# A decoder layer on one core: taking the identity products out of TensorE's lulls in the first seven iterations

**Trace summary.** The page is one execution under the profiler, slowest core; times in us unless marked ns, Lnnn a source line. Parts: engine busy times, 40 slices in busy tenths (PEclk is TensorE's granted clock), DMA queues, the critical chain, the costliest instruction groups (busy, mean ns, idle before and its releaser), DMA issues.

```text
span 892.5 us, 17287 instructions
## 1 busy us (share of the span) xinstructions
PE 630.9 (71%) x6178; PEld 438.2 (49%) x6178; DVE 572.9 (64%) x1586; ACT 494.2 (55%) x857; POOL 345.6 (39%) x502
## 2 busy tenths in 40 slices
PE   3767767677777778787878787878786756588710
PEld 2544343434444455555564646455544444478710
DVE  4657677676857676767677766767745362555447
ACT  1453645354545666666667666665656544366537
POOL 4302041322223344444444536353533252534457
PEclk9998988787878989898989898989887795699965
DMA  5830240202030505050414232332320523488564
GB/s 118 285 135 26 85 149 21 67 10 74 1 129 1 188 2 192 20 174 30 165 42 152 65 129 74 121 112 82 115 77 11 168 79 110 151 316 294 196 183 117
DMA packets 63557, 99.69 MB, mean 112 GB/s; under 512 B 5897, under 2 KB 54161, under 8 KB 57457
## 3 DMA queue, kind: packets, MB, share of 16 engines
q1 hardware_dynamic: 58928, 89.01, 30.4%
q0 software_dynamic: 4544, 9.58, 3.0%
HBM read 58.79 MB, written 38.99 MB: 110 GB/s over the span
## 4 chain that ended last, share of the span: by engine, by line
PE 38%; DVE 30%; ACT 9%; issue 9%; DMA 7%; POOL 3%; SPq 2%; DVEq 0%; POOLq 0%; ACTq 0%
PE U L1756 7%; DVE nmx L1148 5%; PE Y L1546 5%; DVE x_nmx L1249 4%; DMA xg<-rows_dram 4%; PE R L1731 4%; PE X L1642 2%; ACT x_probs L999 2%; PE R L1480 2%; PE U L1654 2%; PE Y L1573 2%; PE R L1509 2%; PE X L1624 1%; PE X L1605 1%; PE R L1516 1%
## 5 line engine op out<-in xcount | busy, mean ns | idle before, releaser
L1148 DVE TENSOR_REDUCE nmx<-R 128x4 f32<-128x1024 f32 x128 | 156.2, 1220 | 82.0 <-PE R L1480 81.9
L965 ACT ACTIVATE probs<-R 128x1024 f32<-128x1024 f32 x128 | 131.2, 1025 | 25.7 <-PE R L1509 24.5
L903 POOL DMA_INDIRECT y_dram<-y_rows,xg x78 | 76.1, 975 | 89.1 <-DVE y_rows L1347 75.8
L839 POOL TENSOR_TENSOR cross_rs<-cross_ve,minus_half 128x2 f32<-128x2 f32 x16 | 11.5, 722 | 179.9 <-DVE cross_ve L1192 179.9
L1546 PE MATMUL Y<-probs,v_sb 128*32 128x256 f32 x1024 | 74.6, 412 | 2.3 <-ACT probs L965 2.3
L1731 PE MATMUL R<-xh,wb 128*128 128x256 f32 x248 | 71.1, 358 | 2.3 <-ACT h_hi L1039 1.1
L1480 PE MATMUL R<-kT_s,qT_s 64*128 64x256 bf16 x512 | 52.0, 283 | 22.0 <-DVE nmx L1148 21.8
L1509 PE MATMUL R<-qT_s,kT_s 64*128 64x256 bf16 x512 | 52.4, 285 | 17.4 <-ACT probs L965 15.7
L885 POOL TENSOR_TENSOR h_lo<-h_full,h_hi 128x512 fp32r<-128x512 f32 x46 | 57.6, 1272 | 11.4 <-ACT h_hi L1039 11.2
L1249 DVE TENSOR_REDUCE x_nmx<-X 128x16 f32<-128x1024 f32 x32 | 39.2, 1224 | 29.7 <-PE X L1624 29.7
L1731 PEld LDWEIGHTS R<-xh,wb 128*128 128x128 f32 x248 | 55.0, 252 | 5.8 <-issue 3.0
(11 more groups left out here) (247 smaller groups left out, 1606.6 us busy)
## 6 DMA issues: line engine op xcount, KB each, us to landing
wb<-w_table SPq DMA_DIRECT2D x39, 1024.0 KB, 5.3
rows_dram<-blank SPq DMA_DIRECT2D x17, 1088.0 KB, 6.1
w_table<-wb SPq DMA_DIRECT2D x8, 1024.0 KB, 6.5
xg<-rows_dram SPq DMA_DIRECT2D x39, 136.0 KB, 5.0
h_full<-in_L_ffn_w_dram SPq DMA_DIRECT2D x16, 256.0 KB, 4.4
x_sb<-in_x_dram SPq DMA_DIRECT2D x16, 128.0 KB, 2.3
out_dram<-x_probs SPq DMA_DIRECT2D x16, 128.0 KB, 1.8
wb<-y_dram SPq DMA_DIRECT2D x2, 896.0 KB, 9.5
```

Source lines behind the costliest of these rows:

```text
L903: pool.indirect_dma_start(out=y_dram[:, :], out_offset=bass.IndirectOffsetOnAxis(ap=xg[:, j % XSLOT, c, D:D + 1].bitcast(U32), axis=0), in ...
L965: nc.scalar.activation(probs[:, q % 2, 1024 * (n % 2):1024 * (n % 2) + 1024], R[:, 2:4, :].rearrange("p a n -> p (a n)"), ACT.Exp, scale=S ...
L1148: nc.vector.tensor_reduce(nmx[:, c, :, 2 * hg:2 * hg + 2], R[:, 0:2, :].rearrange("p a (g s) -> p a g s", g=2), AX.X, ALU.max, negate=True ...
```

**Old kernel.**

| stretch (us) | length | TensorE busy | VectorE busy | ScalarE busy | GpSimd busy | TensorE clock | GB/s |
|---|---|---|---|---|---|---|---|
| 0 to 45 | 45 | 24.62 | 25.93 | 13.91 | 18.66 | 0.96 | 203 |
| 45 to 90 | 45 | 30.91 | 28.85 | 20.24 | 6.15 | 0.89 | 83 |
| 90 to 135 | 45 | 32.54 | 31.11 | 23.08 | 11.33 | 0.88 | 116 |
| 135 to 180 | 45 | 34.35 | 31.03 | 21.06 | 11.24 | 0.77 | 38 |
| 180 to 225 | 45 | 34.36 | 30.14 | 21.95 | 11.24 | 0.82 | 41 |
| 225 to 270 | 45 | 35.05 | 30.85 | 21.71 | 11.24 | 0.81 | 64 |
| 270 to 315 | 45 | 33.29 | 33.59 | 27.43 | 16.32 | 0.89 | 93 |
| 450 to 560 | 110 | 86.22 | 78.27 | 71.18 | 54.49 | 0.89 | 102 |
| whole span | 892.5 | 630.9 | 572.9 | 494.2 | 345.6 | 0.853 | 112 |

**Reference program.**

```python
x = _layernorm(x + _L0_attn_ref(x, ...), axis=-1)
x = _layernorm(x + _L0_xattn_ref(x, ctx_1024, ctx_1024, ...), axis=-1)
x = _layernorm(x + _L0_ffn_ref(x, ...), axis=-1)

# attention:     att = softmax(q k^T * scale) v, then the output projection (self attention alone)
# feed-forward:
top_w, top_idx = jax.lax.top_k(softmax(xf @ router_w.T), 2)
top_w = jax.nn.softmax(top_w, axis=-1)
combine = jnp.sum(jax.nn.one_hot(top_idx, E) * top_w[..., None], axis=1)
h = jax.nn.silu(jnp.einsum('td,efd->tef', xf, w1))
y = jnp.einsum('tef,edf->ted', h, w2) * expert_scale[None, :, None]
out = jnp.einsum('te,ted->td', combine, y)
```

**Modification.** Every `warm_up` and `warm_down` step leaves TensorE's order, and the three functions behind them go. The semaphore waits in them go with them. The order of all other steps, and all other engines, stay as they are.

```diff
-            step("prepare_ffn")(2), step("project_v")(0), step("warm_up")(0, 0), step("prepare_ffn")(3)
-            step("warm_up")(0, 1), step("warm_down")(0, 0), step("prepare_ffn")(4), step("stack_q")(0)
-            step("stack_k")(0), step("prepare_ffn")(5), step("warm_down")(0, 1), step("maximum")(0, 0)
+            step("prepare_ffn")(2), step("project_v")(0), step("prepare_ffn")(3)
+            step("prepare_ffn")(4), step("stack_q")(0)
+            step("stack_k")(0), step("prepare_ffn")(5), step("maximum")(0, 0)
...
             for i in range(4, 15):
...
-                mid("stack_context"), tile(1, "turn"), mid("transpose_y"), mid("project_out"), pre("warm_up", 0)
-                tile(0, "up", 0), new("split_max"), pre("warm_up", 1), tile(0, "up", 1), tile(1, "up", 0)
+                mid("stack_context"), tile(1, "turn"), mid("transpose_y"), mid("project_out")
+                tile(0, "up", 0), new("split_max"), tile(0, "up", 1), tile(1, "up", 0)
                 mid("transpose_x1"), tile(1, "up", 1), old("rank"), mid("project_q"), pre("stack_q"), pre("stack_k")
-                mid("stack_xq"), tile(0, "down"), pre("warm_down", 0), pre("warm_down", 1), mid("maximum_x", 0)
+                mid("stack_xq"), tile(0, "down"), mid("maximum_x", 0)
                 new("exp", 0)
...
-            def keep_busy(bank, n):
-
-                for _ in range(n):
-                    nc.tensor.matmul(bank[:, 0:2 * P], identb[:, :], identb[:, :].unsqueeze(1).to_broadcast([P, 2, P]),
-                                     start=True, stop=True)
-
-            def warm_up(b, k):
-
-                if b >= FIRST_TILED:
-                    return
-                if b >= 1:
-                    pe.wait_ge(qT_ready, 2 * b)
-                if b >= 2:
-                    pe.wait_ge(probs_ready, 8 * (b - 1))
-                keep_busy(R[:, 2 + k, :], 6)
-
-            def warm_down(b, k):
-
-                if b >= FIRST_TILED:
-                    return
-                pe.wait_ge(v_ready, 2 * b + 2)
-                keep_busy(U[:, :], 6)
-
```

More of the change, by code:

```diff
@@ L505, in order_pe @@
             step("project_x")(0), step("prepare_ffn")(0), step("prepare_ffn")(1), step("project_qk")(0)
-            step("prepare_ffn")(2), step("project_v")(0), step("warm_up")(0, 0), step("prepare_ffn")(3)
-            step("warm_up")(0, 1), step("warm_down")(0, 0), step("prepare_ffn")(4), step("stack_q")(0)
-            step("stack_k")(0), step("prepare_ffn")(5), step("warm_down")(0, 1), step("maximum")(0, 0)
+            step("prepare_ffn")(2), step("project_v")(0), step("prepare_ffn")(3)
+            step("prepare_ffn")(4), step("stack_q")(0)
+            step("stack_k")(0), step("prepare_ffn")(5), step("maximum")(0, 0)
             step("prepare_ffn")(6), step("prepare_ffn")(7), step("maximum")(0, 1), step("project_x")(1)
-            step("warm_up")(1, 0), step("maximum")(0, 2), step("warm_up")(1, 1), step("project_qk")(1)
+            step("maximum")(0, 2), step("project_qk")(1)
             step("maximum")(0, 3), step("prepare_ffn")(8), step("maximum")(0, 4), step("project_v")(1)
-            step("prepare_ffn")(9), step("maximum")(0, 5), step("warm_down")(1, 0), step("maximum")(0, 6)
+            step("prepare_ffn")(9), step("maximum")(0, 5), step("maximum")(0, 6)
             step("prepare_ffn")(10), step("stack_q")(1), step("maximum")(0, 7), step("prepare_ffn")(11)
-            step("split_max")(0), step("warm_down")(1, 1), step("stack_k")(1), step("exp")(0, 0)
+            step("split_max")(0), step("stack_k")(1), step("exp")(0, 0)
             step("prepare_ffn")(12), step("maximum")(1, 0), step("prepare_ffn")(13), step("maximum")(1, 1)
@@ L520, in order_pe @@
             step("maximum")(1, 4), step("exp")(0, 7), step("context")(0), step("maximum")(1, 5)
-            step("values")(0, 3), step("normalize")(0), step("maximum")(1, 6), step("warm_up")(2, 0)
+            step("values")(0, 3), step("normalize")(0), step("maximum")(1, 6)
             step("stack_context")(0), step("transpose_y")(0), step("project_v")(2), step("project_out")(0)
             step("maximum")(1, 7), step("transpose_x1")(0), step("project_q")(0), step("split_max")(1)
-            step("warm_up")(2, 1), step("stack_k")(2), step("stack_xq")(0), step("stack_q")(2)
-            step("maximum_x")(0, 0), step("warm_down")(2, 0), step("exp")(1, 0), step("warm_down")(2, 1)
+            step("stack_k")(2), step("stack_xq")(0), step("stack_q")(2)
+            step("maximum_x")(0, 0), step("exp")(1, 0)
             step("maximum_x")(0, 1), step("maximum")(2, 0), step("exp")(1, 1), step("split_max_x")(0)
@@ L533, in order_pe @@
             step("maximum")(2, 6), step("values")(1, 3), step("normalize")(1), step("maximum")(2, 7)
-            step("stack_context")(1), step("transpose_y")(1), step("project_out")(1), step("warm_up")(3, 0)
-            step("split_max")(2), step("warm_up")(3, 1), step("transpose_x1")(1), step("rank")(0)
+            step("stack_context")(1), step("transpose_y")(1), step("project_out")(1)
+            step("split_max")(2), step("transpose_x1")(1), step("rank")(0)
             step("project_q")(1), step("stack_q")(3), step("stack_k")(3), step("stack_xq")(1)
-            step("warm_down")(3, 0), step("warm_down")(3, 1), step("maximum_x")(1, 0), step("exp")(2, 0)
+            step("maximum_x")(1, 0), step("exp")(2, 0)
             for i in range(4, 15):
@@ L1760, in down @@
                 mm.then_inc(down_ps, 1)
-            order_pe(steps_of(warm_up=warm_up, warm_down=warm_down,
+            order_pe(steps_of(
                 prepare_ffn=prepare_ffn, project_x=project_x, project_qk=project_qk, project_v=project_v,
```

**Predicted.** No engine is full; each iteration of about 41 us is a loop of waits between TensorE, VectorE, ScalarE and GpSimd. Clock losses of 3 to 6 us, with 1 us credited early, sum to about 3 us more: 898 us, range 891 to 905.

**Effect.** Run time went up by 0.82%.

The changed kernel takes 905.15 us in the median (902.91 to 908.22), the kernel before, run beside it, 897.85 us (893.49 to 903.55). The ratio is 1.0082, 95% interval 1.0059 to 1.0105: slower by 0.0082 x 897.85 = 7.4 us. The profiled execution after took 905.17 us, with a span of 903.3 us and a mean granted clock of 0.829.

What follows compares the result with a forecast made beforehand.

Steps and rivals of the forecast that it cites:

- The 2.67 us per iteration that the products take on the chain of waits: Iterations 2 to 6: 12 products per iteration stand on the chain, 13 us at face value; almost none expected back.
- The products behind the last stack are covered: Second place, 12 products per iteration: TensorE waits 0.26 and 1.02 us for ScalarE after them, so removal frees nothing.
- 1.3 us lost in iterations with the fast query projection and some tenths in all, 3 to 6 us together: Iterations 2 to 6: without products TensorE idles before the query projection, giving the slow clock case or worse each time.
- 1 us gained in the first 100 us: Start: 48 products leave a TensorE that also prepares weights; 1 us credited.
- The way to the other side: Early products stand on the path, clock returns as soon from real work: about 888 us; faster by over 0.5%: 0.15.

**Why the prediction was right about the clock and wrong about where it costs.**

The forecast was 898 us, about 3 us slower, within 891 to 905 us; the change measured 905.15 us, 7.4 us slower than the kernel before beside it (ratio 1.0082, interval 1.0059 to 1.0105), just above the range. Part of the distance in time is the starting point: the forecast added 3 us to 895.14 us, the median of three runs, and the kernel before beside the change took 897.85 us. The rest is the sum, 3 us in place of 7.4. The cause is TensorE's clock, as forecast, but the loss falls at two places for which the forecast had nothing or a gain: in the loop after the products end, above all in iteration 8, where cross attention and self attention meet a long stretch at 1.2 GHz (3.0 us), and in the weight preparation at the start (some 3 us, with the open ends below). The iterations for which it was forecast lose nothing in sum.

The time of a stretch below is taken between VectorE's additions that take up the output projection of a batch, one per iteration: that of batch 2 stands in iteration 4, that of batch 5 in iteration 7.

- **The 2.67 us per iteration that the products take on the chain of waits are not to be had: right.** The turn of the normalized tokens starts 0.06 us after VectorE has finished them without the products, 0.05 us after with them. From batch 2 to batch 5, iterations that held products, the changed kernel takes 123.5 us and the kernel before 124.1 us. That is 0.6 us less, where the chain at face value showed 2.67 in each iteration, and it is no more than traces differ: with the 84 products around the turn of the maxima kept, the same stretch took 122.4 us, with the 120 of iterations 2 to 6 kept 124.0 and 122.7 us.
- **The products behind the last stack are covered: right, and they give nothing either.** With those 84 left out and the other 84 kept, the kernel took 0.9995 of the time before (0.9968 to 1.0023).
- **1.3 us lost in iterations with the fast query projection and some tenths in all, 3 to 6 us together: wrong.** The forecast had the query projection at the lower clock in every one of iterations 2 to 6 without the products, and that came (1.22 or 1.23 us in the first trace, before 0.71 in two of the five). But from its start to the cross scores it took 7.12 and 7.09 us in iterations 5 and 6, beside 6.29 us (fast) and 7.56 us (slow) before. The forecast took the slow case of the kernel before as the least that each iteration would cost; without the products it is 0.47 us shorter. These iterations lost nothing in sum.
- **Nothing set down for the iterations after the products end: wrong, here the loop loses.** In iteration 8 the changed kernel meets a long stretch at 1.2 GHz (clock 0.57 over 12 us, 0.86 with twelve products kept in iteration 6). The cross-attention products, the cross values and sixteen self-attention values stand one behind the other at that level, 1.07 us becoming 1.93 us for the last. The iteration takes 43.9 us in place of 41.5 us, and over the nine iterations from batch 5 to batch 14 it is 393.9 us in place of 390.9 us: 3.0 us. Twelve products put back in iteration 6 alone bring it to 391.0 us, and the whole kernel to a ratio of 1.0015 (0.9992 to 1.0039), where the changed kernel beside it has 1.0087.
- **What tips iteration 8 is, as far as the traces show, how the pipeline stands to the clock's falls and rises.** In the four traces with the long step the clock falls 16.5 us after batch 5's addition, just ahead of a run of products, and stays low until 26.8 us after it; in the six others it falls 16.8 to 17.6 us after it and is back by 21.0 us. The work up to there is nearly the same. The twelve products save 0.36 us directly (40.95 us in place of 41.31 from the addition of batch 4 to that of batch 5), and the fall then comes 16.9 us after the addition in place of 16.5. In the kernel before the same step takes 42.01 us and iteration 8 is short all the same, so it is the place of the clock's fall that goes with the outcome and not the time saved in iteration 6. That the few tenths decide it is read from ten traces; no run moved them alone.
- **1 us gained in the first 100 us: wrong in sign.** The forecast took the 48 early products for work that TensorE could do without. They hold its clock while it prepares weights: from 20 to 40 and from 40 to 60 us its mean is 0.91 to 1.00 in the three traces with all of them and 0.50 to 0.83 in the five without any. With the 120 later products kept and the 48 gone the kernel took 1.0034 of the time before (1.0011 to 1.0057), some 3 us more, and its loop ran as before (390.9 and 391.5 us). The size is less sure than the sign: with only the twelve of iteration 6 and none of the 48 the ratio is 1.0015 (0.9992 to 1.0039), with the 48 and the 12 together 0.9996 (0.9971 to 1.0021), and these intervals overlap.
- **The way to the other side did not come.** About 888 us was to come out if the early products only stood in the way and the clock came back as soon without them; no run shows that figure. Without them the clock is lower, and the products do not stand in the way: the output projection of batch 2 is taken up at 161.1 to 162.9 us in the three traces with all the 48, at 162.1 to 165.5 us in the five without any.
- **The place of the instructions is not the cause in the loop.** With all 168 in place but 8 columns wide, batch 5 to batch 14 took the 393.9 us of the changed kernel. That kernel's ratio of 1.0032 lies between that of all the products (1) and that of none (1.0082); why it is not that of none stays open.

With the twelve products in iteration 6 TensorE was busy 5.13 us from 242.2 to 249.0 us and had a clock of 1.00 from 249.0 to 252.4 us; without them it was busy 2.49 us from 242.0 to 248.8 us and stayed at 0.50 up to 252.2 us. The Trainium skill, page "TensorE: Matmul & The Clock Gate", Part 1 on the HAM clock gate, says that "the default state is throttled, and activity releases the throttle". These two traces agree. That of the kernel before shows that more work is not enough by itself: TensorE was busy 5.15 us from 239.7 to 246.5 us, and the clock was still 0.50 from 246.5 to 249.9 us.

Two parts of the sum aren't settled. Behind batch 14 no kernel differs from another, and all enter that part at the same step of the loop, but it took 216.3 us in the trace before and 222.4 and 220.2 us in the two of the change; over ten traces it spreads from 216.3 to 222.4 us. Its chain runs through the fetch of the routed rows (DMA 17.1% of the chain there before, 19.7% after), and the clock dips there in some traces and not in others (1.00 before and 0.89 after between 790 and 850 us). Whether some of the 7.4 us belongs there, by way of the earlier loss or by chance, single traces cannot tell. The traces of the change put 2 to 4 us in the start and 3.0 us in the loop. And the twelve products of iteration 6 give back 904.34 - 897.73 = 6.6 us in the medians, of which the loop shows 3.0 us; where the rest comes from no trace shows.

**What to carry to other kernels.**

Work that fills a lull on an engine may stand on the chain of waits and yet cost nothing, and what it gives may fall due in a later stage: look at the clock of the iterations behind it, not only at those that hold it. Few such products can be enough: here 60 of 168 gave the whole gain within 0.3%, and the 84 behind the stacks gave none that could be measured. Before such filling is taken out as useless, its two halves should be tried alone.

**What the runs showed of the hardware.**

- In this pipeline a few tenths of a us in how it stands to the changes of TensorE's clock go with a fixed step of time. From batch 5 to batch 14 ten traces of eight kernels show two groups and nothing between: 390.9 to 391.7 us in six, 393.9 to 394.0 us in four. In the first group the clock falls 16.8 to 17.6 us after VectorE takes up the output projection of batch 5, in the second 16.5 us after it.
- The mean clock is a poor measure of the loss. With the 84 products behind the last stack left out it fell from 0.850 to 0.839 (medians over the executions) and the kernel took 0.9995 of the time before; with the 120 products of iterations 2 to 6 left out it fell to 0.840 and the kernel took 1.0031.
- The clock at the start varies between executions of one kernel: with the 120 later products kept and the 48 early ones left out, it was 0.83 between 40 and 60 us in one trace and 0.50 in the other. The Trainium skill, page "TensorE: Matmul & The Clock Gate", Part 1, calls the ramp run-variable; these two traces agree.
